# The own rows of x: loaded transposed, or transposed by TensorE from x as it is loaded

**Profile.** The page is one execution under the profiler, slowest core; times in us unless marked ns, Lnnn a source line. Parts: engine busy times, 40 slices in busy tenths (PEclk is TensorE's granted clock), DMA queues, the critical chain, the costliest instruction groups (busy, mean ns, idle before and its releaser), DMA issues.

```text
span 155.7 us, 3058 instructions; the slowest of 8 cores (152.1 to 155.7 us)
## 1 busy us (share of the span) xinstructions
PE 135.2 (87%) x1112; PEld 129.7 (83%) x1112; DVE 124.8 (80%) x303; ACT 96.7 (62%) x167; POOL 3.7 (2%) x13
## 2 busy tenths in 40 slices
PE   7978799999975976899999999999999999998500
PEld 7947799989874975899999999899999999998300
DVE  0277797789575929999999989999999999397570
ACT  3026767678446627888666578589999850640442
POOL 2000000000000000000000000000000000003030
PEclk9999999999999999999999999999999999999985
DMA  2899999997999999999999999999999830000012
GB/s 21 255 299 344 312 323 328 315 314 231 308 247 379 302 305 298 321 331 323 351 341 336 315 328 292 285 299 331 360 332 344 292 145 8 0 0 4 8 59 67
DMA packets 12687, 39.13 MB, mean 251 GB/s; under 512 B 1408, under 2 KB 2176, under 8 KB 12672
## 3 DMA queue, kind: packets, MB, share of 16 engines
q1 hardware_dynamic: 12672, 38.94, 78.4%
HBM read 38.41 MB, written 0.52 MB: 250 GB/s over the span
## 4 chain that ended last, share of the span: by engine, by line
DMA 47%; PE 23%; SPq 10%; DVE 9%; issue 5%; ACT 3%; POOL 1%; ACTq 0%; DVEq 0%; POOLq 0%
DMA adj<-adjT 47%; PE acc_a L664 18%; SPq L261 5%; SPq L278 4%; PE acc_b L664 4%; ACT mask L322 2%; DVE wts L461 2%; DVE wts L453 2%; POOL rstd L305 1%; DVE dot L431 1%; DVE stats L585 1%; DVE x_all L561 1%; DVE x_all L578 1%; DVE x_acc L485 1%; PE acc_b L727 1%
## 5 line engine op out<-in xcount | busy, mean ns | idle before, releaser
L322 ACT ACTIVATE mask<-adj 128x1024 bf16<-128x1024 int32 (+1 forms) x65 | 66.8, 1033 | 27.0 <-DMA adj<-adjT 26.5
L664 PE MATMUL acc_a<-z_all,wts 128*128 128x129 f32 x640 | 76.1, 277 | 6.9 <-DVE wts L453 5.5
L664 PEld LDWEIGHTS acc_a<-z_all,wts 128*128 128x128 f32 x640 | 73.1, 192 | 9.3 <-issue 7.5
L453 DVE SCALAR_TENSOR_TENSOR wts<-r,u,mask 128x1024 f32<-128x1024 f32 (+1 forms) x50 | 61.0, 1235 | 12.7 <-ACT mask L322 9.9
L664 PE MATMUL acc_b<-z_all,wts 128*128 128x129 f32 x384 | 45.1, 277 | 2.0 <-DVE wts L453 1.8
L664 PEld LDWEIGHTS acc_b<-z_all,wts 128*128 128x128 f32 x384 | 43.7, 192 | 3.2 <-issue 2.5
L339 ACT ACTIVATE z_all<-x_all,z_all 128x128 f32<-128x128 f32 x64 | 24.0, 387 | 0.0
L461 DVE SCALAR_TENSOR_TENSOR wts<-r,u,mask 128x512 f32<-128x512 f32 x32 | 21.7, 746 | 2.7 <-ACT mask L322 2.7
L431 DVE SCALAR_TENSOR_TENSOR dot<-x_all,k_key 128x128 f32<-128x128 f32 x64 | 14.7, 285 | 2.7 <-DMA x_all<-x 2.7
L378 ACT ACTIVATE s_t<-acc_b 128x256 f32<-128x256 f32 (+2 forms) x4 | 1.3, 381 | 12.6 <-PE acc_b L717 12.6
L650 PEld LDWEIGHTS acc_a<-ones 128*128 128x128 f32 x44 | 7.7, 270 | 1.5 <-DVE ones L420 1.1
(11 more groups left out here) (59 smaller groups left out, 45.2 us busy)
## 6 DMA issues: line engine op xcount, KB each, us to landing
adj<-adjT SPq DMA_DIRECT2D x64, 512.0 KB, 17.9
x_all<-x SPq DMA_DIRECT2D x16, 256.0 KB, 15.6
s_t<-xT SPq DMA_DIRECT2D x2, 256.0 KB, 6.4
out<-x_all SPq DMA_DIRECT2D x2, 128.0 KB, 2.0
out<-x_all SPq DMA_DIRECT2D x1, 192.0 KB, 2.3
wa_t<-WTa SPq DMA_DIRECT2D x1, 65.0 KB, 2.5
w_in<-W SPq DMA_DIRECT2D x1, 64.0 KB, 16.9
out<-x_all SPq DMA_DIRECT2D x1, 64.0 KB, 2.2
```

The costliest lines, as they stand in the source:

```text
L322: return nc.scalar.activation(mask[:, i % MASK_SLOTS, lo:hi], adj[:, i % ADJ_SLOTS, lo:hi], ACT.Relu, scale=OPEN)
L453: return nc.vector.scalar_tensor_tensor(out=wts[:, i % W_SLOTS, lo:hi], in0=r[:, lo:hi], scalar=u[:, i:i + 1], in1=mask[:, i % MASK_SLOTS, ...
L664: return nc.tensor.matmul(acc(c, t), lhs, z_all[:, j, :], start=j == START[c] and place(c, t)[1] == 0, stop=j == END[c] - 1, skip_group_ch ...
```

**Starting point.**

| what | before |
|---|---|
| median of 2 runs | 158.0 us (157.55 to 158.44) |
| the profiled execution: its own time, span of its slowest core | 157.45 us, 155.7 us |
| spans of the 8 cores | 152.1 to 155.7 us |
| TensorE matmul busy | 135.2 us (87%) |
| VectorE busy | 124.8 us (80%) |
| ScalarE busy, idle before the masks for an adjacency load | 96.7 us (62%), 26.5 us |
| DMA: queue of the loads and stores | 38.94 MB, 78.4% of 16 engines' span |
| HBM read | 38.41 MB |

**Computes.**

```python
Wh = h @ W
s_key = Wh @ a1
s_qry = Wh @ a2
e = leaky_relu(s_qry[:, None] + s_key[None, :], negative_slope=0.2)
scores = where(adj > 0, e, -1e9)
h_prime = softmax(scores, axis=1) @ Wh
x = layernorm(x + elu(h_prime))
```

**Change tried.**

`xT` is no longer an input and its two loads (256 KB each) are gone. TensorE transposes the eight own blocks of `x_all` into PSUM in two halves, ScalarE copies each half to `xq_t`, and the query scores follow; the spread of the greatest key score now stands behind the first half of the query scores. The input x is laid out by pieces, so that each of the 16 loads of x reads one contiguous run of 256 KB; before, each partition's 2 KB lay some KB from the next partition's. The matmuls on ones that fill TensorE's idle time at the start (`keep_warm`) go from 10 to 4 and from 7 to 4 in their second and third places.

```diff
--- before.py
+++ after.py
@@ -55,7 +37,7 @@
 UNITS = [(0, 2), (2, 4), (4, 7), (7, 8)]
 NU = len(UNITS)
 STORE_ORDER = [0, 1, 2, 3]
-WARM = (5, 10, 7)
+WARM = (5, 4, 4)
 SLOPE = 0.8
 OPEN = 2.0 ** 96
 FLOOR = -82.0
@@ -95,7 +77,7 @@
     return range(half * T // 2, half * T // 2 + T // 2)
 
 
-def build(nc, x, xT, adjT, W, WTa, out):
+def build(nc, x, adjT, W, WTa, out):
     F32, BF16, I32 = mybir.dt.float32, mybir.dt.bfloat16, mybir.dt.int32
     ALU, ACT, AX = mybir.AluOpType, mybir.ActivationFunctionType, mybir.AxisListType
 
@@ -167,6 +149,7 @@
 
         warm_ps = (acc_a if in_a[0] else acc_b)[:, 0, 0:P]
         k_qry_ps = (acc_a if in_a[0] else acc_b)[:, 2, 0:P]
+        xt_ps = [(acc_a if in_a[0] else acc_b)[:, bank, :] for bank in (1, 3)]
         sq_ps = [(acc_a if in_a[1] else acc_b)[:, half, :] for half in range(2)]
         k_key_ps = spare[:, 0:D]
         x_mean_ps = spare[:, 0:D]
@@ -200,7 +183,8 @@
 
         s_wa = sem("wT_and_a_loaded")
         s_w = sem("w_loaded")
-        s_xq = [sem(f"xT_half{half}_loaded") for half in range(2)]
+        s_xtp = sem("halves_of_own_x_transposed_in_psum")
+        s_xq = sem("halves_of_own_x_transposed")
         s_x = [sem(f"x_piece{k}_loaded") for k in range(len(X_PIECES))]
         s_adj = [sem(f"adj_loaded{i}") for i in range(ADJ_SLOTS)]
         s_ones = sem("ones_ready")
@@ -257,14 +241,10 @@
 
             def load_x(k):
                 c, lo, hi, _ = X_PIECES[k]
-                rows = x[START[c] * P:END[c] * P, :].rearrange("(p b) d -> p b d", p=P)
-                sp.dma_start(x_all[:, START[c] + lo:START[c] + hi, :], rows[:, lo:hi, :]).then_inc(s_x[k], 16)
+                sp.dma_start(x_all[:, START[c] + lo:START[c] + hi, :], x[k, :, :, :]).then_inc(s_x[k], 16)
 
             load_x(0)
             load_x(1)
-            for half in range(2):
-                q = slice(half * HQ, half * HQ + HQ)
-                sp.dma_start(xq_t[:, q], xT[:, q]).then_inc(s_xq[half], 16)
             for i in range(NB):
                 for k, (_, _, _, before) in enumerate(X_PIECES):
                     if before == i:
@@ -313,6 +293,9 @@
 
             act.wait_ge(s_kq, 1)
             nc.scalar.activation(k_qry[:, :], k_qry_ps, ACT.Copy).then_inc(s_kqc, 1)
+            for half in range(2):
+                act.wait_ge(s_xtp, half + 1)
+                nc.scalar.activation(xq_t[:, half * HQ:half * HQ + HQ], xt_ps[half], ACT.Copy).then_inc(s_xq, 1)
 
             def masks(i, lo=0, hi=NQ):
 
@@ -683,12 +666,22 @@
                 nc.tensor.matmul(spread_ps, sk_max[:, c:c + 1].to_broadcast([P, P]), ident[:, :],
                                  start=True, stop=True).then_inc(s_spread, 1)
 
-            spread(0)
-            pe.wait_ge(s_kqc, 1)
-            for half in range(2):
-                pe.wait_ge(s_xq[half], 16)
+            def query_scores(half):
+                pe.wait_ge(s_kqc, 1)
+                pe.wait_ge(s_xq, half + 1)
                 nc.tensor.matmul(sq_ps[half], k_qry[:, :], xq_t[:, half * HQ:half * HQ + HQ],
                                  start=True, stop=True).then_inc(s_sq, 1)
+
+            pe.wait_ge(s_const, 1)
+            for half in range(2):
+                pe.wait_ge(s_x[half], 16)
+                for t in range(half * T // 2, half * T // 2 + T // 2):
+                    last = nc.tensor.transpose(xt_ps[half][:, t % (T // 2) * P:t % (T // 2) * P + P], x_all[:, t, :],
+                                               ident[:, :])
+                last.then_inc(s_xtp, 1)
+            query_scores(0)
+            spread(0)
+            query_scores(1)
             keep_warm(WARM[2])
 
             for i in range(FULL):
@@ -788,13 +781,16 @@
             steps.append(np.concatenate([whole[j][:, q] for j in blocks_of(i)], axis=1)[None])
         return np.ascontiguousarray(np.concatenate(steps))
 
+    def pieces(x_own):
+        parts = [x_own[START[c] * P:END[c] * P].reshape(P, CHUNKS[c], D) for c in range(NC)]
+        return np.ascontiguousarray(np.stack([parts[c][:, lo:hi] for c, lo, hi, _ in X_PIECES]))
+
     maps = []
     for core in range(CORES):
         own = slice(core * NQ, (core + 1) * NQ)
         order = key_order(core)
         maps.append({
-            "x": np.ascontiguousarray(x[order]),
-            "xT": np.ascontiguousarray(x[own].reshape(P, T, D).transpose(2, 1, 0).reshape(D, NQ)),
+            "x": pieces(x[order]),
             "adjT": blocks(adj[own], order),
             "W": np.ascontiguousarray(W),
             "WTa": np.ascontiguousarray(np.concatenate([W.T, a.reshape(2, D).T], axis=1)),
```

**Estimate beforehand.** Loads were taken to set the pace to about 70 us, then TensorE, with VectorE almost full, until the tail. 158.0 - 1.6 (bytes of xT) - 0.2 (contiguous runs) + 0.2 (start) = 156.4 us, range 154.0 to 158.2 us.

**Outcome.** Run time went down by 4.0%.

The kernel takes 151.41 us (median of 11 runs, 151.0 to 152.69) against 157.93 us before (10 runs, 157.41 to 158.54), a ratio of 0.9598 with a 95% interval of 0.9568 to 0.9629: 6.5 us, or 4%, where 1.6 us was forecast. The slowest core's span went from 155.7 to 149.8 us. Two of the ten runs of the kernel with 16 KB between the rows of the fifth chunk, the last experiment, fell in a slower state of the chip and are left out of its figures.

What follows compares the result with a forecast made beforehand.

Steps and rivals of the forecast that it cites:

- the term for the layout of x: Loads of x: bytes and packets stay the same; contiguous runs were given 0.2 us for a better rate, a guess.
- The bytes of xT: Load queue ahead of the first adjacency block: two loads of 256 KB go, 0.52 MB at 314 to 323 GB/s, 1.6 us.
- The start: Before the first r: transposes, copy and score product fit roughly into 2.4 us; absorbed, or gives back 0.2 us.
- The rival that forecast a slower kernel: At the start: first r 2 to 3 us late, slots fill, loads stop, clock falls; 159.5 us; slower by over 2%: 0.04.
- what the loads gain after 70 us does not arrive: After 70 us TensorE sets the pace until the tail; only load gains ahead of 70 us reach the end undivided.

**Why the prediction was wrong.**

**The main cause was there as a guess of 0.2 us.** The kernel took 151.41 us where 156.4 us was forecast, and the step that failed is the term for the layout of x: since the bytes and the packets of x stay the same, the contiguous runs were put at 0.2 us. With the contiguous layout alone, the loads of `xT` kept, the kernel took 153.23 us where the kernel before took 157.54 us: 4.3 us, two thirds of the whole gain of 6.5 us. Packets of the same size did not take the same time: in the fourth chunk of x, whose rows lie 8 KB apart from partition to partition, a packet of 2 KB took 208 ns in the first of its four pieces, and 114 ns in the changed kernel. That chunk is the cause by itself. With only its four pieces made contiguous the kernel took 153.49 us. Left strided but with 10 KB between rows, it had a ratio of 0.975 to the kernel before, against 0.973 with these pieces contiguous.

**How four loads of 256 KB cost over 4 us.** The adjacency loads, each of which adds to its semaphore in 16 parts, came later in two ways of about equal size, read from the landings of adjacency block 28 (one profiled execution of each kernel, mean of 8 cores) in the kernel before and in the one with the contiguous layout alone. The median of its 16 parts landed at 65.3 us and at 63.1 us: 2.2 us of rate, which fits the dip to 251 GB/s from 35 to 45 us on the slowest core, where the layout alone had 324. The last part came 4.4 us behind the median and 1.9 us behind it: 2.5 us of unequal progress. The masks wait for the last part, so both count, and 4.7 us of delay is in line with the 4.3 us of the time. The parts don't close up again: they are still 7.2 us apart at blocks 44 to 47, against 3.9 us.

One block is not enough to judge by: with 8.5 KB between rows the last part of block 28 came only 0.5 us behind that of contiguous pieces, and the kernel was 1.9 us slower. The last eight adjacency loads tell more. The table has what each kernel gained on the kernel before, in us, as means of 8 cores in one profiled execution:

| kernel | median part of the last eight loads | their last part | span of a core |
|---|---|---|---|
| the whole change | 3.0 | 5.4 | 5.4 |
| contiguous layout alone | 2.0 | 3.7 | 3.8 |
| fourth chunk alone contiguous | 1.8 | 3.1 | 3.4 |
| fourth chunk 8.5 KB apart | 1.9 | 2.1 | 2.3 |
| transposes alone | 1.9 | 1.6 | 1.5 |

The spans follow the last part within 0.3 us, and the median part does not tell the last four kernels apart. That the unequal landing makes the loss is read from this agreement; no run changed the landing without changing the layout of x.

The Trainium skill, page "DMA: Bandwidth & Descriptors", section "Why a DMA increments its semaphore by 16 and not by 1", says that a load runs on up to 16 engines that finish independently, and that only the full 16 means that the data is there; the 16 separate landings of each load in this trace agree.

**The bytes of xT were sized about right.** 0.52 MB at 314 to 323 GB/s was put at 1.6 us. With the transposes on TensorE and the strided x put back, the kernel took 155.65 us against 157.54 us: 1.9 us, ratio 0.9875 (0.9824 to 0.9926), an interval in which 1.6 us lies. The adjacency's blocks 0 to 12 landed 1.5 to 2.2 us earlier in it. That kernel also has the shorter filling of TensorE at the start and the later spread of the greatest key score, and no run takes these apart.

**The start cost nothing that shows.** It was to be absorbed or to cost 0.2 us. On the slowest core the transposes of eight blocks and their copies were done at 8.3 us, before the spread of the greatest key score began, and the exponentials of the scores did not come late: as the mean of the cores they began at 9.65 us in place of 10.54 us. The rival that forecast a slower kernel, a late start that fills the slots and lets the clock fall, did not come about: the granted clock is 1.00 in every stretch of the slowest core from the start up to 110 us.

**That what the loads gain after 70 us does not arrive was too strong.** TensorE was busy for 20.00 of 20 us from 70 to 90 us in the kernel before, but the chain of work that ended last went through an adjacency load until 90.7 us even there, and until 74.3 us in the changed kernel (start us, us; the last such pieces, before and after):

```profile
74.79 15.89 DMA adj<-adjT
```

```profile
56.12 18.19 DMA adj<-adjT
```

With rows 16 KB apart in the fifth chunk, which is loaded from 62 to 84 us, the kernel took 156.16 us, against 151.69 us with 10 KB on the same chip. So loads that come late mostly after 70 us can cost as much (4.5 us) as those with 8 KB between rows from 34 to 53 us did.

**What could have been seen.** The page of the kernel before had the dip: slices at 231 and 247 GB/s among neighbours above 300, where the fourth chunk of x is loaded. The prediction took its rates from the stretches beside it, 20 to 30 and 50 to 70 us, and so it used a rate for the whole time that did not hold in the one place that mattered.

**What stays open.** The runs show that 8 KB and 16 KB between rows cost and that 10 KB does not, that the pieces with 4 KB cost nothing measurable, and that 8.5 KB is half a remedy. The 4 KB show that a power of two between the rows is not by itself what costs, and no rule for the distance follows from these cases. The runs don't show where in the memory's path the packets wait, why the 16 parts drift apart rather than being late together, nor which engines were idle in the dip.

**What to carry to other kernels.**

When several loads of the same size and packet count share a full queue, look at the rate in slices before using an average, and at the distance in DRAM between the rows that neighbouring partitions read: in this kernel four loads out of 84 with 8 KB between rows cost 4 us, and either one contiguous run or 2 KB of padding takes that away. Judge a full load queue not by its rate alone but by how far apart the parts of a load land, since the consumer waits for the last: here the cores' spans followed the last part within 0.3 us. An input that is only a rearrangement of another one is worth its bytes at the granted rate (1.9 us for 0.52 MB here), as long as TensorE has idle time at that place.

**What was not expected of the hardware.**

- Packets of 2 KB read 8 KB apart took 147 to 208 ns on average in three of the four pieces of the fourth chunk of x and 92 ns in the last, contiguous ones 103 to 126 ns in three kernels, with the same destination.
- The cost does not end with the loads that cause it: the 16 parts of the later adjacency loads, which are the same in both kernels, landed 6.3 to 7.2 us apart (means of four loads) from block 24 to the end, against 2.9 to 3.9 us after the change.
- A padding of 512 bytes behind each partition's rows of that chunk brought the median landing of block 28 to that of contiguous pieces (63.5 us in both), and left the parts 5.3 us apart in place of 3.7 us.
- With the fifth chunk's rows 16 KB apart, core 0 moved 308 GB/s from 78 to 92 us at a DMA share of 0.99, and its TensorE ran 75 matmuls; with 10 KB it moved 321 GB/s and ran 124.
